# Reordering the first steps and the small float32 matmuls of a cross-attention and expert kernel

**Profile.** The page is one execution under the profiler, slowest core; times in us unless marked ns, Lnnn a source line. Parts: engine busy times, 40 slices in busy tenths (PEclk is TensorE's granted clock), DMA queues, the critical chain, the costliest instruction groups (busy, mean ns, idle before and its releaser), DMA issues.

```text
span 483.1 us, 8148 instructions
## 1 busy us (share of the span) xinstructions
PE 425.8 (88%) x2908; PEld 297.0 (61%) x2908; DVE 372.0 (77%) x472; ACT 318.5 (66%) x482; POOL 140.8 (29%) x252
## 2 busy tenths in 40 slices
PE   4218799999899998999789899979999999999995
PEld 2105465556555555556456566857788888888883
DVE  6178877866777777678887337999788888888886
ACT  2403677767576675776657666886677777777773
POOL 6310234437627467167127650100000000000000
PEclk9655999999999999999989998999999999999999
DMA  7787235524465644555243165304354562222202
GB/s 248 209 246 165 65 107 132 178 71 128 111 192 149 211 103 143 182 148 156 81 154 117 59 179 219 115 18 111 113 175 174 190 195 94 89 87 87 88 1 90
DMA packets 43113, 64.96 MB, mean 134 GB/s; under 512 B 10064, under 2 KB 21728, under 8 KB 42880
## 3 DMA queue, kind: packets, MB, share of 16 engines
q1 hardware_dynamic: 41680, 63.62, 43.7%
q10 hardware_dynamic: 1392, 0.80, 0.6%
HBM read 47.49 MB, written 17.69 MB: 135 GB/s over the span
## 4 chain that ended last, share of the span: by engine, by line
PE 64%; DVE 26%; issue 4%; ACT 3%; DMA 0%; POOL 0%; ACTq 0%; DVEq 0%
PE banks L1217 16%; DVE maxes L778 14%; PE banks L1118 9%; PE banks L1132 9%; PE banks L1204 5%; PE banks L1206 5%; PE banks L1205 5%; PE banks L1102 5%; DVE k_pad L952 2%; DVE probs L948 2%; PE banks L1040 2%; PE banks L1033 2%; PE banks L1074 1%; PE banks L1052 1%; PE banks L1029 1%
## 5 line engine op out<-in xcount | busy, mean ns | idle before, releaser
L602 ACT ACTIVATE probs<-banks 128x512 f32<-128x512 f32 x256 | 137.7, 598 | 65.3 <-PE banks L1118 64.3
L778 DVE TENSOR_REDUCE maxes<-banks 128x4 f32<-128x2048 f32 x64 | 146.3, 2286 | 21.5 <-PE banks L1102 21.3
L1118 PE MATMUL banks<-q_shift,k_pad 128*128 128x256 f32 x512 | 100.1, 318 | 0.4 <-ACT probs L602 0.2
L1118 PEld LDWEIGHTS banks<-q_shift,k_pad 128*128 128x128 f32 x512 | 72.2, 194 | 30.5 <-issue 18.2
L948 DVE TENSOR_TENSOR probs<-probs,v_one 128x1024 f32<-128x1024 f32 x64 | 78.3, 1225 | 13.5 <-ACT probs L673 12.4
L679 ACT ACTIVATE k_pad<-probs 128x1024 fp32r<-128x1024 f32 x64 | 67.9, 1061 | 28.4 <-PE banks L1217 18.6
L952 DVE TENSOR_TENSOR k_pad<-probs,k_pad 128x1024 fp32r<-128x1024 f32 x64 | 78.9, 1233 | 8.3 <-ACT k_pad L679 2.8
L673 ACT ACTIVATE probs<-banks,b 128x1024 f32<-128x1024 f32 x64 | 71.4, 1117 | 18.9 <-PE banks L1206 18.8
L1132 PE MATMUL banks<-probs,v_one 128*32 128x256 f32 x1024 | 70.3, 393 | 0.0
L1217 PE MATMUL banks<-k_pad 128*128 128x512 f32 x192 | 49.6, 395 | 4.2 <-DVE k_pad L952 4.2
L1102 PE MATMUL banks<-k_pad,q_stack 32*128 32x512 f32 x256 | 34.5, 528 | 20.4 <-DVE maxes L778 18.3
(11 more groups left out here) (139 smaller groups left out, 492.2 us busy)
## 6 DMA issues: line engine op xcount, KB each, us to landing
v_one<-expert_weights SPq DMA_DIRECT2D x32, 512.0 KB, 3.8
k_pad<-k_rows SPq DMA_DIRECT2D x128, 64.0 KB, 2.1
k_rows<-k_hi SPq DMA_DIRECT2D x16, 256.0 KB, 3.2
q_stack<-q_rows SPq DMA_DIRECT2D x32, 128.0 KB, 2.8
w_raw<-in_experts SPq DMA_DIRECT2D x16, 256.0 KB, 3.7
k_pad<-w_kept SPq DMA_DIRECT2D x16, 256.0 KB, 5.0
w_kept<-w_hi SPq DMA_DIRECT2D x12, 256.0 KB, 3.4
w_kept<-w_lo SPq DMA_DIRECT2D x12, 256.0 KB, 3.7
```

The lines of the kernel that those rows point to most:

```text
L602: act.activation(probs[:, kt:kt + 2, i, :], bank_of("unit", u).rearrange("p (k q) -> p k q", k=2), ACT.Exp, scale=SCALE).then_inc(exp_done, 1)
L778: dve.tensor_reduce(maxes[:, b % 2, qt, g, :], sc, AX_X, ALU.max).then_inc(max_done, 1)
L1118: last = pe.matmul(bank[:, s * NQ:(s + 1) * NQ], k_pad[u // 8 % KBUFS][:, i, (kt + s) * P:(kt + s + 1) * P], q_shift[:, u // 16 % 2, g % 2 ...
```

**Timings so far.**

| | before |
|---|---|
| median of 3 runs | 487.35 us (486.19 to 487.52) |
| profiled execution | 484.92 us, its span 483.1 us |
| TensorE matmul busy | 425.8 us (88%) |
| VectorE busy | 372.0 us (77%) |
| ScalarE busy | 318.5 us (66%) |
| TensorE busy from 0 to 40 us | 13.31 us |
| TensorE busy from 50 to 250 us | 182.09 us |

**Task.**

```python
x = x + tanh(g_xattn) * mha(layernorm(x), ctx, ctx, mask)   # 8 batches, 256 queries, 512 keys, 16 heads of 8, width 128
h = layernorm(x)                                            # 2048 tokens
probs = softmax(h @ router_w + router_b)                    # 16 experts
topw, topi = top_k(probs, 4); topw = topw / sum(topw)
combine = sum(one_hot(topi, 16) * topw[..., None], axis=2)
moe = sum(combine[:, e] * (gelu(h @ w1[e] + b1[e]) @ w2[e] + b2[e]) for e in range(16))   # hidden width 256
x = x + tanh(g_ffn) * moe
```

**Patch.** The tasks for the heads, the output projection and the logits move from between the second and third unit of a block to the end of the block, behind the values; the transposes of the maxima stay in front and become float32r matmuls by an identity in float32r. VectorE does the shift at the head of a block, before the next row maximum. At the start, the first batch alone is prepared ahead of the jump, from a load of x cut in half; its normalised rows are written by VectorE, the fill of one key buffer moves to GpSimd, and the queries are stacked by group of heads. The second batch is projected between the first score steps, and its halves are made on GpSimd. The statistics of the other 12 tiles of x are spread over three blocks.

```diff
...
-        neg_m = sb("neg_m", [P, 2, QT, P])
+        neg_m = sb("neg_m", [P, 2, QT, P], F32R)
...
         ORDER = [("max_t", 0)]
         for k in range(B * BLOCKS):
             for_act, for_dve = passing(k // BLOCKS, k % BLOCKS)
-            ORDER += [("unit", HG * k), ("unit", HG * k + 1), for_dve, ("unit", HG * k + 2), ("unit", HG * k + 3), for_act]
+            is_max = for_dve is not None and for_dve[0] == "max_t"
+            ORDER += [("unit", HG * k), ("unit", HG * k + 1), for_dve if is_max else None, ("unit", HG * k + 2),
+                      ("unit", HG * k + 3), for_act, None if is_max else for_dve]
...
-                sp.wait_ge(klo_ok, b + 1)
-                for at, half in ((0, k_hi), (1, k_lo), (2, k_hi)):
+                for at, half in ((0, k_hi), (2, k_hi), (1, k_lo)):
+                    if half is k_lo:
+                        sp.wait_ge(klo_ok, b + 1)
                     sp.dma_start(kd[:, 8 + 8 * at:16 + 8 * at, :].rearrange("h d n -> h (d n)"),
                                  half[:, :].bitcast(F32)).then_inc(st_k, 16)
...
-                for i in range(HG):
-                    src = q_rows[b % 2][HG * i:HG * (i + 1), :, :].rearrange("g r n -> r g n")
-                    sp.dma_start(q_stack[R * i:R * (i + 1), b % 2, :, :].bitcast(F32), src).then_inc(ld_q[b % 2], 16)
+                for g in range(G):
+                    stack_group(b, g)
+
+            def stack_group(b, g):
+
+                src = q_rows[b % 2].rearrange("(i g) r n -> g i r n", g=G)[g]
+                sp.dma_start(q_stack[:, b % 2, g, :].bitcast(F32), src).then_inc(ld_q[b % 2] if b else ld_q0[g], 16)
...
             context(0)
-            for n in range(2):
-                sp.dma_start(k_rows[n][:, 0:8, :].rearrange("h r n -> h (r n)"), t["sel"][:, 0:8 * NK]).then_inc(ld_rowsk, 16)
-                sp.dma_start(q_rows[n][:, 0:8, :].rearrange("h r n -> h (r n)"), t["sel"][:, 8 * NK:]).then_inc(ld_rowsk, 16)
-            context(1)
+            first_rows(0)
             sp.dma_start(mask_all, t["maskq"].rearrange("b q k -> (b q k)").rearrange("(p n) -> p n", p=P).bitcast(U16)).then_inc(
                 ld_mask, 16)
+            first_rows(1)
+            context(1)
             keys_to_scratch(0)
+            sp.wait_ge(qlo_ok, 1)
+            sp.dma_start(query_rows(0, 2), q_lo[:, :].bitcast(F32)).then_inc(st_q, 16)
             sp.wait_ge(ld_rowsk, 64)
             pad_keys(0)
-            stack_queries(0)
+            sp.wait_ge(st_q, 48)
+            stack_group(0, 0)
             for n in range(1, G):
                 pad_keys(n)
+                stack_group(0, n)
+            sp.dma_start(x_sb[:, 2 * QT:, :], t["x"][2 * NQ:, :].rearrange("(t p) f -> p t f", p=P)).then_inc(ld_x, 16)
             mask_q(0)
...
             no_keys(0)
             no_keys(1)
+
+            pool.wait_ge(ln_done[0], QT)
             no_keys(2)
-            ln_x(0)
-            ln_x(1)
+            no_keys(3)
             no_keys(4)
             pool.memset(v_one[:, 1, :, :, :], 0.0).then_inc(v_zero[1], 1)
             pool.wait_ge(v_zero[1], 1)
             pool.memset(v_one[:, 1, :, :, D:D + 1].rearrange("p t h r -> p (t h) r"), 1.0).then_inc(v_zero[1], 1)
...
+            ln_x(1)
             bias_q(0)
             bias_t(0)
+            k_halves(1)
+            q_halves(1)
             bias_q(1)
             for b in range(B):
...
-            act.dma_start(x_sb[:, 0:2 * QT, :], t["x"][0:2 * NQ, :].rearrange("(t p) f -> p t f", p=P)).then_inc(ld_x0, 16)
...
+            act.dma_start(x_sb[:, QT:2 * QT, :], t["x"][NQ:2 * NQ, :].rearrange("(t p) f -> p t f", p=P)).then_inc(ld_x1, 16)
             act.dma_start(rows[:, :], t["rows"].partition_broadcast(P)).then_inc(ld_rows, 16)
+            act.wait_ge(minus_ok, 2)
+            act.activation(mask_sum[:, :], ones[:, :], ACT.Identity, bias=minus_kept[:, :])
...
             k_hi_half(0)
-            act.wait_ge(v_zero[0], 2)
-            v_out(0)
             xn_t_copy(0)
             q_hi_half(0)
             act.wait_ge(qhi_ok, 1)
-            act.wait_ge(qlo_ok, 1)
-            for at, half in ((0, q_hi), (1, q_hi), (2, q_lo)):
-                act.dma_start(q_rows[0][:, 8 + 8 * at:16 + 8 * at, :].rearrange("h d n -> h (d n)"),
-                              half[:, :].bitcast(F32)).then_inc(st_q, 16)
+            for at in range(2):
+                act.dma_start(query_rows(0, at), q_hi[:, :].bitcast(F32)).then_inc(st_q, 16)
+            act.wait_ge(v_zero[0], 2)
+            v_out(0)
 
             act.wait_ge(ld_mask, 16)
             act.wait_ge(minus_ok, 1)
             act.activation(probs[:, 0:2, :, :].rearrange("p k i q -> p (k i q)").bitcast(BF16), mask_all, ACT.Identity,
                            bias=minus_kept[:, :], accum_out=mask_sum[:, :]).then_inc(sum_ok, 1)
-            k_hi_half(1)
             act.wait_ge(ld_rows, 16)
             act.activation(tgates[:, :], gates, ACT.Tanh).then_inc(tanh_ok, 1)
+            k_out(1)
             xn_t_copy(1)
-            q_hi_half(1)
+            q_out(1)
...
+            def first_rows():
+
+                dve.wait_ge(ln_step[0], LN_FIRST)
+                for q in range(QT):
+                    dve.tensor_scalar(xn[:, q, :], x_sb[:, q, :], meanvar[:, 0, q, 0:1], rstd[:, 0, 1, q:q + 1],
+                                      ALU.subtract, ALU.mult).then_inc(ln_done[0], 1)
+
...
-                dve.tensor_scalar(col[:, :, :, :, 0].bitcast(F32R), top, -1.0, None, ALU.mult).then_inc(negm_hi, 1)
+                dve.tensor_scalar(col[:, :, :, :, 0], top, -1.0, None, ALU.mult).then_inc(negm_hi, 1)
                 dve.wait_ge(negm_hi, m + 1)
-                dve.tensor_tensor(col[:, :, :, :, 1], top, col[:, :, :, :, 0], ALU.add).then_inc(negm_ok, 1)
+                dve.tensor_tensor(col[:, :, :, :, 1], top, col[:, :, :, :, 0].bitcast(F32), ALU.add).then_inc(negm_ok, 1)
...
+            dve.memset(minus_kept[:, :], -KEPT).then_inc(minus_ok, 1)
+            dve.memset(ones[:, :], 1.0).then_inc(minus_ok, 1)
             dve.memset(v_one[:, 0, :, :, :], 0.0).then_inc(v_zero[0], 1)
-            dve.memset(k_pad[3][:, :, :].bitcast(F32), 0.0).then_inc(k_zero[3], 1)
             dve.wait_ge(v_zero[0], 1)
             dve.memset(v_one[:, 0, :, :, D:D + 1].rearrange("p t h r -> p (t h) r"), 1.0).then_inc(v_zero[0], 1)
             dve.wait_ge(ld_x0, 16)
-            x_statistics(slice(0, 2 * QT), 0)
+            for step in range(3):
+                x_statistics(slice(0, QT), 0, step)
+            first_rows()
             dve.wait_ge(ld_cols, 16)
             k_lo_half(0)
-            dve.memset(minus_kept[:, :], -KEPT).then_inc(minus_ok, 1)
-            dve.memset(ones[:, :], 1.0).then_inc(minus_ok, 1)
-            dve.memset(neg_m[:, :, :, :], 0.0).then_inc(minus_ok, 1)
+            q_lo_half(0)
+            dve.memset(neg_m[:, :, :, :].bitcast(F32), 0.0).then_inc(minus_ok, 1)
             dve.tensor_copy(bv_wide[:, :], cols[:, 3:4].to_broadcast([P, P])).then_inc(bv_ok, 1)
+            dve.wait_ge(ld_x1, 16)
+            for step in range(3):
+                x_statistics(slice(QT, 2 * QT), LN_FIRST, step)
             dve.wait_ge(ld_ident, 16)
             dve.tensor_copy(ident_b[:, :], ident[:, :]).then_inc(ident_ok, 1)
-            q_lo_half(0)
-            k_lo_half(1)
-            dve.wait_ge(bvo_full, 1)
-            dve.wait_ge(ld_rows, 16)
-            dve.tensor_tensor(tg_bo[:, :], banks[:, 5, 0:E], rows[:, 0:E], ALU.add).then_inc(bvo_ok, 1)
-            dve.wait_ge(bvo_ok, 1)
-            dve.wait_ge(tanh_ok, 1)
-            dve.tensor_scalar(tg_bo[:, :], tg_bo[:, :], tgates[:, 0:1], None, ALU.mult).then_inc(tgbo_ok, 1)
-            q_lo_half(1)
+            dve.tensor_copy(ident_r[:, :], ident[:, :]).then_inc(ident_ok, 1)
...
             minus_max(0)
             shift(0)
+            row_max(LEAD - 1)
+            gated_bo()
             for k in range(B * BLOCKS):
                 b, kk = k // BLOCKS, k % BLOCKS
-                n = k + LEAD - 1
+                task, at = passing(b, kk)[1] or ("", 0)
+                if task == "max_t":
+                    shift(at)
+                n = k + LEAD
                 if n < B * BLOCKS:
                     row_max(n)
                     if n % 4 == 3:
                         minus_max(n // 4)
-                task, at = passing(b, kk)[1] or ("", 0)
                 if task.startswith("heads_t"):
                     normalise(at, int(task[-1]))
-                if task == "max_t":
-                    shift(at)
...
-                if b == 0 and kk == 1:
-                    dve.wait_ge(ld_x, 16)
-                    x_statistics(slice(2 * QT, TT), 4 * QT + 11)
+                if b == 0 and 1 <= kk < 4:
+                    if kk == 1:
+                        dve.wait_ge(ld_x, 16)
+                    x_statistics(slice(2 * QT, TT), 2 * LN_FIRST, kk - 1)
...
```

(151 more changed lines are left out.)

5 lines of the change are left out of this document (4 added, 1 removed).

**After the run.** New time over old: 0.9905, so faster.

The changed kernel took 482.24 us (median, 480.52 to 484.20) against 486.95 us for the kernel before on the same chip: ratio 0.9905, 95% interval 0.9881 to 0.9928, or 4.7 us faster. The forecast was 477 us, 10 us faster. The profiled execution of the changed kernel has a span of 478.7 us, 4.4 us less than before.

The account below looks back on a forecast made before the run. The prediction took the kernel as bound by latency at the start and by TensorE in attention; 4.5 + 1.5 + 3.5 + 1 = 10.5 us off 487.35 gave about 477 us, range 470 to 485.

Parts of the forecast that it names:

- The start: Before the first scores: batch 1 leaves the chain (2.5 us) and the mask sum starts about 2 us earlier, 4.5 us together.
- flag matmul, compare and jump: From the mask sum's end at 18.78 us to the first scores: about 1.91 us, so scores at 20.7 instead of 23.18.
- The statistics: Statistics of the other tiles, in one block before, spread over three so that scores run beside them: 1.5 us off.
- The attention: Attention blocks, taken as bound by TensorE with short waits: 3.5 us from negated maxima and 1 us from float32r transposes.
- the negated maxima: TensorE's 7.7 us wait for them in attention: ready about a task earlier in the new order, 3.5 us off.
- float32r: Transposes of maxima, 6.1 us in all in float32: as float32r perhaps 1 us comes off.
- The way to the other side: Strongest way to end slower: matmuls at block ends hold a bank, 0.3 us in each of 64 blocks, about 496 us; slower: 0.10.

**Why the prediction was right in its direction and wrong in its size.**

The main cause of the measured 4.7 us is the new order of the attention blocks (tasks behind the values, VectorE's row maximum before its other work). Each block has one row maximum, and from the 13th to the 60th the kernel before takes 181.3 us and the changed one 174.0; five other kernels with the new order took 174.0 to 174.3, and the changed kernel with the old order put back 181.2. In this stretch TensorE's wait for row maxima fell from 6.9 to 0.4 us. TensorE's half of the new order and VectorE's were always changed together, so what each is worth alone is open.

The sum behind the forecast was 10.5 us: 6.0 from the start and the statistics, of which nothing was left at the 13th row maximum, and 4.5 from attention, which gave 7.2. The last four blocks then gave 0.8 us back.

What the new start (the first batch alone prepared ahead of the jump) is worth is not settled. Alone, with the old order, it measured 489.27 us, ratio 1.0035 (1.0004 to 1.0066): slower, if anything. With the new order and finely cut statistics the kernel took 481.60 us with the new start and 482.12 us with the old one, the same within their intervals. With the new order and the statistics in one block it took 482.89 us with the new start (0.9864 to 0.9931) and 485.19 us with the old one (0.9929 to 0.9978), intervals that just touch, which speaks for some 2 to 3 us. The new order did less with the old start and one block of statistics for two reasons that its trace shows: TensorE stood for 4.2 us and ran slowly behind it, which made the 13th row maximum 3.3 us late, and the last four blocks took 2.5 us more than before.

Point by point:

- **The start, forecast 4.5 us off the first scores: mis-sized, 2.1 us measured, and none of it left at the 13th row maximum.** The steps that I counted came: the mask sum began at 12.60 us instead of 15.07 and the flag was ready at 17.2 instead of 22.2. The failing step was "flag matmul, compare and jump should take about the 1.91 us that TensorE now idles before the scores": that took one wait as the only one. The queries came through DRAM into their stack by a second path, in the kernel before issued until 18.9 us and landing about 2.7 us later, and in the changed kernel this path ended TensorE's wait: its load was issued at 16.63 us and landed 4.4 us later. The loads of the kernel before landed in 2.4 to 2.9 us; the change stacks the queries by group of heads, in loads of another shape, and whether that made this one slower was not tested.
- **The lead after that.** 0.6 us went in the first negations of the maxima, which ran beside GpSimd's new work for batch 1 (0.24 and 0.65 us instead of 0.18 and 0.19). The Trainium skill, "SBUF — State Buffer", section "SBUF: two separate sides", says that GpSimd shares one pair of ports with VectorE operations of certain kinds as an exclusive lock, held for a whole instruction by whichever starts first. The traces agree: in two of the experiments' kernels a negation beside a GpSimd operation of 1.26 us took 1.24, and one beside an operation of 1.04 us took 1.01, and they ended with it.
- **The statistics, forecast 1.5 us for spreading them so that "scores run beside them": wrong, zero as changed.** The lead grew by 1.4 us at the eighth row maximum, where the kernel before had TensorE waiting 2.2 us for the whole block. It was lost again two blocks on: in batch 0 no tasks fill the blocks, scores and row maxima follow each other at 2.9 to 3.0 us, and the last 2.2 us of statistics fell in this bare loop. TensorE stood 1.6 us, then ran at the lower clock for 3.4 us. With the statistics put back into one block, the kernel took 482.89 us, the same. Cut finer, in a kernel with the new order and the old start, they brought the ratio from 0.9954 to 0.9910; these intervals overlap.
- **The attention, forecast 4.5 us (3.5 for the negated maxima, 1 for float32r): 7.2 us measured, for another reason.** The wait for negated maxima did fall from 7.7 to 1.1 us, but the transposes now wait 6.4 us for a bank held by logits or heads, so that their idle time stayed at 8 us. The gain is in the wait for row maxima, 9.5 to 2.4 us from 45 us on: the traces show that VectorE now reduces the next scores before it takes up the projection's residual, and not after. Float32r gave nothing: 6.0 us busy against 6.1, and 481.60 us with float32 put back.
- **The way to the other side,** 0.3 us in each block for banks held at its end, came at a third of that: 6.4 us over 64 blocks is 0.1 each, and the shorter wait for row maxima outweighs it. In the last batch one such wait was 1.9 us, and the last four blocks took 15.2 us instead of 14.4. The clock is not the difference there: the kernel before also paused, for 1.6 us, and both had 3.4 us at the lower level behind it. Four of the five other kernels with the new order lost more at this place: they waited 2.1 to 2.3 us for the same bank, had 6.8 us at the lower level, and took 16.7 to 17.0 us for these blocks, so that some 2.5 of the 7.2 us went back.

**What to carry to other kernels.**

When several paths lead to one point, shortening the one that ends last gains only the distance to the next one; read the landing of every load that the first instruction waits for, not only the wait that the trace names. Work that is moved out of a long preparation into a bare loop of two engines is free only in pieces smaller than the idle time of that loop (here a row maximum of 2.3 us in a step of 2.9 to 3.0). And put a task's follow-up behind the reduction that the next matmuls wait for, not before it: here the new order that does this was worth 7.2 us in 47 blocks.

**What the runs showed of the hardware.**

A short pause of TensorE could cost more afterwards than in itself. In the profiled executions, pauses of 1.6, 1.6, 1.7, 2.3, 2.8 and 4.2 us each came with 3.4 to 10.2 us at the lower of its two clock levels, in the longest ones from before the pause ended (worked out from the granted clock in windows of 1 us), and the kernel without such a pause between 51 and 69 us had no fall there. It is not certain, though: the kernel before paused for 2.2 us near 50 us and its clock stayed up, and in the kernel with the maxima in float32 a wait of 1.3 us left it up as well. In the last batch all eight kernels paused for 1.6 to 2.3 us; in six of them 3.4 to 6.8 us at the lower level followed, in two none. The Trainium skill, "TensorE: Matmul & The Clock Gate", section "HAM oscillation — how this bites in real kernels", describes waits in the middle of a kernel that send the clock down so that the next work starts slowly. The traces agree in most of these pauses, and not in the others named. Such falls may also be why executions of one kernel differ by up to 1.2% here (485.36 to 491.14 us for the kernel before on one chip); that was not tested.

The granted clock that the trace records is no sure guide in a kernel's first part: from 20 to 45 us it reads 0.50 in the kernel before and 1.00 in the changed one, while the same four score matmuls take 0.80 us in both, against 0.51 us later.
